# Nearest-neighbour message passing: earlier selection, and batch 1's norms as two fp32r products

## What was changed

Batch 0's fp32 norm product comes before the last channel tile of its Gram matrix, and its copy ahead of other work of ScalarE. GpSimd, not VectorE, makes the last context tail of batch 1. VectorE forms score rows 2 and 3 of batch 0 in one instruction, and makes the tail of batch 1's sums after choosing for row 2; ScalarE makes the head. Batch 1's norms are a product of head and one of tail in fp32r, issued after two row tiles of the last channel tile. GpSimd marks two rows per instruction, and waits for the tail of the sums before it starts the weight tails and activation tails. Both halves of the first product's tail are one instruction of VectorE.

```diff
...
         ident_bf = sb("ident_bf", [P, P], BF16)
-        ones = sb("ones", [P, P])
+        ones = sb("ones", [P, P], FP32R)
+        sum_head = sb("sum_head", [P, N], FP32R)
+        sum_tail = sb("sum_tail", [P, N], FP32R)
         taken_bf = sb("taken_bf", [P, P], BF16)
...
         def _(pool):
-            pool.memset(ones[:, :], 1.0).then_inc(consts_ready, 1)
+            pool.memset(ones[:, :].bitcast(FP32), 1.0).then_inc(consts_ready, 1)
             pool.memset(margin[:, :], -MARGIN).then_inc(consts_ready, 1)
...
+            def add_selves(b, r):
+                n = b * NT + r
+                first, step = n * N + r * P, N + P
+                own = left[:, :, :].rearrange("p n f -> p (n f)")[:, first:first + 2 * step]
+                own = own.rearrange("p (k f) -> p k f", f=step)[:, :, 0:P]
+                pool.wait_ge(left_ready, n + 2)
+                pool.tensor_tensor(own, own, taken_bf[:, :].rearrange("p (k f) -> p k f", k=1).to_broadcast([P, 2, P]),
+                                   ALU.add).then_inc(self_added, 2)
...
+            pool.wait_ge(xyz_tail_ready[1], CT - 1)
+            pool.wait_ge(xyz_head_ready[1], CT)
+            pool.tensor_tensor(xyz_tail[:, 1, CT - 1, :], xyz[:, 1, CT - 1, :],
+                               xyz_head[:, 1, CT - 1, :].bitcast(FP32), ALU.subtract).then_inc(last_xyz_tail_ready, 1)
             pool.wait_ge(squares_ready[1], 2)
...
             add_squares(0, 2, square_sums_ready[1])
-            add_self(0, 0)
+            add_selves(0, 0)
+            pool.wait_ge(sum_tail_ready, 1)
             wt_tails(0)
             first_tails(0)
-            add_self(0, 1)
-            add_self(0, 2)
-            add_self(0, 3)
+            add_selves(0, 2)
             first_tails(1)
-            add_self(1, 0)
+            add_selves(1, 0)
             form_rank(1, 0)
-            add_self(1, 1)
             add_self(1, 2)
...
                 cols = COPIED[r]
+                if (b, r) == (0, 0):
+                    se.wait_ge(ve_rank_ready[0], 1)
                 se.wait_ge(gram_done[b], ENDING.index(r) + 1)
...
+            def sum_heads():
+                se.wait_ge(square_sums_ready[1], 1)
+                se.activation(sum_head[:, :], squares[:, 1, 0, :], ACT.Copy).then_inc(sum_head_ready, 1)
...
             square(1, 0)
+            half_norms(0)
             square(1, 1)
+            own_copy(0, 3)
             own_copy(0, 0)
-            half_norms(0)
-            own_copy(0, 3)
             own_copy(0, 1)
...
             first_act(0)
+            sum_heads()
             first_act_heads(1)
             first_act(1)
+            for r in ENDING[:2]:
+                own_copy(1, r)
             half_norms(1)
-            for r in ENDING:
+            for r in ENDING[2:]:
                 own_copy(1, r)
...
+            def xyz_tail_pair(b, c):
+                ve.wait_ge(xyz_head_ready[b], c + 2)
+                ve.tensor_tensor(xyz_tail[:, b, c:c + 2, :], xyz[:, b, c:c + 2, :],
+                                 xyz_head[:, b, c:c + 2, :].bitcast(FP32),
+                                 ALU.subtract).then_inc(xyz_tail_ready[b], 2)
...
+            def sum_tails():
+                ve.wait_ge(sum_head_ready, 1)
+                ve.tensor_tensor(sum_tail[:, :], squares[:, 1, 0, :], sum_head[:, :].bitcast(FP32),
+                                 ALU.subtract).then_inc(sum_tail_ready, 1)
+            def form_ranks(b, r, count):
+                if r == 0:
+                    ve.wait_ge(norms_copied[b], 1)
+                    ve.wait_ge((gram_done if b == 0 else own_copied)[b], 1)
+                if r + count > 1:
+                    ve.wait_ge(mirror_done[b], r + count - 1)
+                if count == 1:
+                    ve.tensor_tensor(rank[:, b, r, :], gram[b][r][:, :], norms[:, b, :],
+                                     ALU.subtract).then_inc(ve_rank_ready[b], 1)
+                else:
+                    ve.tensor_tensor(rank[:, b, r:r + 2, :], pair[2 * b + r // 2][:, :, :],
+                                     norms[:, b:b + 1, :].to_broadcast([P, 2, N]),
+                                     ALU.subtract).then_inc(ve_rank_ready[b], 2)
...
                 if r in VE_ROWS[b]:
-                    if r == 0:
-                        ve.wait_ge(norms_copied[b], 1)
-                        ve.wait_ge(own_copied[b], 1)
-                    else:
-                        ve.wait_ge(mirror_done[b], r)
-                    ve.tensor_tensor(rank[:, b, r, :], gram[b][r][:, :], norms[:, b, :],
-                                     ALU.subtract).then_inc(ve_rank_ready[b], 1)
                     ve.wait_ge(ve_rank_ready[b], VE_ROWS[b].index(r) + 1)
...
             def t_tails(b, k):
-                for h in range(H):
-                    ve.wait_ge(t_head_ready[b], made(k, H, h + 1))
-                    ve.tensor_tensor(t_tail[:, b, h:NT:H, :], t_ps[b][h][:, :].rearrange("p (j o) -> p j o", j=TPB),
-                                     t_head[:, b, h:NT:H, :].bitcast(FP32), ALU.subtract).then_inc(t_tail_ready[b], 1)
+                ve.wait_ge(t_head_ready[b], made(k, H, H))
+                ve.tensor_tensor(t_tail[:, b, :, :].rearrange("p (j h) o -> p h j o", h=H),
+                                 pair[1 - b][:, :, :].rearrange("p h (j o) -> p h j o", j=TPB),
+                                 t_head[:, b, :, :].rearrange("p (j h) o -> p h j o", h=H).bitcast(FP32),
+                                 ALU.subtract).then_inc(t_tail_ready[b], H)
...
             add_squares(0, 2, square_sums_ready[0])
-            xyz_tails(1, range(CT))
-            for r in range(NT):
-                choose(0, r)
+            xyz_tail_pair(1, 0)
+            xyz_tails(1, [2])
+            form_ranks(0, 0, 1)
+            choose(0, 0)
+            form_ranks(0, 1, 1)
+            choose(0, 1)
+            form_ranks(0, 2, 2)
+            choose(0, 2)
+            sum_tails()
+            choose(0, 3)
+            form_ranks(1, 0, 1)
             choose(1, 0)
+            form_ranks(1, 1, 1)
             choose(1, 1)
+            form_ranks(1, 2, 1)
             choose(1, 2)
...
             def gram_tiles(b, c, tiles=range(NT)):
-                pe.wait_ge(xyz_tail_ready[b], c + 1)
+                if (b, c) == (1, CT - 1):
+                    pe.wait_ge(last_xyz_tail_ready, 1)
+                else:
+                    pe.wait_ge(xyz_tail_ready[b], c + 1)
                 for r in tiles:
...
-            def column_norms(b):
-                pe.wait_ge(square_sums_ready[b], 1)
-                pe.matmul(norms_ps[b][:, :], ones[:, :], squares[:, b, 0, :], start=True,
-                          stop=True).then_inc(norms_done[b], 1)
+            def first_column_norms():
+                pe.wait_ge(square_sums_ready[0], 1)
+                pe.matmul(norms_ps[0][:, :], ones[:, :].bitcast(FP32), squares[:, 0, 0, :], start=True,
+                          stop=True).then_inc(norms_done[0], 1)
+            def second_column_norms():
+                pe.wait_ge(sum_head_ready, 1)
+                pe.matmul(norms_ps[1][:, :], ones[:, :], sum_head[:, :], start=True, stop=False)
+                pe.wait_ge(sum_tail_ready, 1)
+                pe.matmul(norms_ps[1][:, :], ones[:, :], sum_tail[:, :], start=False,
+                          stop=True).then_inc(norms_done[1], 1)
...
             gram_tiles(0, 2)
-            gram_tiles(0, 3, ENDING[:1])
             pe.wait_ge(consts_ready, 5)
-            column_norms(0)
-            gram_tiles(0, 3, ENDING[1:])
+            first_column_norms()
+            gram_tiles(0, 3, ENDING)
             gram_tiles(1, 0, [0])
...
             gram_tiles(1, 2)
+            gram_tiles(1, 3, ENDING[:2])
             pe.wait_ge(ve_rank_ready[0], 3)
-            column_norms(1)
-            gram_tiles(1, 3, ENDING)
+            second_column_norms()
+            gram_tiles(1, 3, ENDING[2:])
             pe.wait_ge(wt_tail_ready, 1)
```

More of the change, by code:

```diff
@@ L113, in knn_message_passing @@
         xyz_tail_ready = [sem(f"xyz_tail_ready{b}") for b in range(B)]
+        last_xyz_tail_ready = sem("last_xyz_tail_ready")
         gram_done = [sem(f"gram_done{b}") for b in range(B)]
@@ L120, in knn_message_passing @@
         square_sums_ready = [sem(f"square_sums_ready{b}") for b in range(B)]
+        sum_head_ready = sem("sum_head_ready")
+        sum_tail_ready = sem("sum_tail_ready")
         norms_done = [sem(f"norms_done{b}") for b in range(B)]
```

## The computation

```python
sq = jnp.sum(xyz * xyz, axis=1)
d2 = sq[:, :, None] + sq[:, None, :] - 2.0 * jnp.einsum('bdn,bdm->bnm', xyz, xyz)
_, idx = jax.lax.top_k(-d2, 8)
for i in range(4):
    shortcut = points
    p = _lrelu(points)
    g = _group_point(p, idx_t)
    c = jnp.einsum('oi,bin->bon', w_center[i], p)
    gn = jnp.einsum('oi,bikn->bokn', w_neighbor[i], g)
    points = (c + gn.sum(axis=2)) / 9.0 + shortcut
# w_center and w_neighbor are the same array, of 2 layers
```

## Baseline

| | before |
|---|---|
| median of 3 runs | 79.3 us |
| profiled execution, its own time | 78.62 us |
| its span in the profile | 76.8 us |
| TensorE (PE) busy | 73.7 us, 96% |
| VectorE (DVE) busy | 60.2 us, 78% |
| ScalarE (ACT) busy | 46.4 us, 60% |
| GpSimd (POOL) busy | 17.4 us, 23% |

### One profiled run, no edit

One profiled execution on the slowest core, in us unless ns is written; L12 is line 12 of the kernel. 1 busy time (PEld: TensorE's weight loads), 2 busy tenths in 40 slices (PEclk: granted clock), 3 DMA queues, 4 the chain that ended last, 5 costly groups with the idle time before them and its releaser, 6 DMA issues.

```text
span 76.8 us, 1125 instructions
## 1 busy us (share of the span) xinstructions
PE 73.7 (96%) x412; PEld 62.8 (82%) x412; DVE 60.2 (78%) x99; ACT 46.4 (60%) x86; POOL 17.4 (23%) x29
## 2 busy tenths in 40 slices
PE   5999999999999999999999999999999999999970
PEld 4679969997999977788988888898888888988870
DVE  0079898999999999777699978779987768999440
ACT  6299999998756996956725073881409295410000
POOL 6200017799999780000000000000000000000000
PEclk9999999999999999999999999999999999999999
DMA  0998996003033633000000000000000000000734
GB/s 0 311 284 308 381 396 230 9 0 68 0 68 75 130 73 68 0 9 0 4 0 0 0 0 0 0 0 0 0 0 9 0 0 0 0 0 0 273 137 137
DMA packets 6757, 5.70 MB, mean 74 GB/s; under 512 B 4064, under 2 KB 4832, under 8 KB 6752
## 3 DMA queue, kind: packets, MB, share of 16 engines
q1 hardware_dynamic: 6752, 5.64, 23.6%
HBM read 3.67 MB, written 1.05 MB: 61 GB/s over the span
## 4 chain that ended last, share of the span: by engine, by line
PE 96%; DVE 0%; issue 0%
PE pair L525 39%; PE pair L450 19%; PE pair L513 14%; PE pair L489 7%; PE pair L518 7%; PE pair L549 4%; PE pair L472 2%; PE pair L466 2%; DVE feat L410 0%; PE pair L480 0%; PE pair L483 0%
## 5 line engine op out<-in xcount | busy, mean ns | idle before, releaser
L525 PE MATMUL pair<-mix,t_tail 128*128 128x512 f32 (+2 forms) x68 | 17.8, 383 | 0.0
L525 PE MATMUL pair<-mix,t_head 128*128 128x512 f32 (+2 forms) x68 | 17.6, 381 | 0.0
L525 PEld LDWEIGHTS pair<-mix,t_tail 128*128 128x128 f32 x68 | 12.4, 188 | 2.6 <-DVE t_tail L381 0.3
L525 PEld LDWEIGHTS pair<-mix,t_head 128*128 128x128 f32 x68 | 12.2, 188 | 2.3 <-issue 0.3
L292 ACT ACTIVATE act_head<-feat 128x512 fp32r<-128x512 f32 x12 | 7.5, 627 | 9.9 <-DVE feat L399 9.9
L513 PE MATMUL pair<-wt_parts,act_head 128*128 128x512 f32 x48 | 11.9, 391 | 0.0
L404 DVE TENSOR_TENSOR act_tail<-act,act_head 128x512 fp32r<-128x512 f32 x12 | 8.3, 692 | 3.9 <-ACT act L293 3.8
L450 PE MATMUL pair<-xyz_head 128*128 128x256 f32 (+1 forms) x32 | 10.8, 352 | 0.0
L513 PEld LDWEIGHTS pair<-wt_parts,act_head 128*128 128x128 f32 x48 | 8.8, 188 | 1.7
L285 ACT ACTIVATE t_head<-pair 128x512 fp32r<-128x512 f32 x12 | 6.5, 597 | 6.1 <-PE pair L518 6.1
L450 PE MATMUL pair<-xyz_tail,xyz_head 128*128 128x256 f32 (+1 forms) x32 | 9.8, 310 | 0.0
(11 more groups left out here) (50 smaller groups left out, 99.4 us busy)
## 6 DMA issues: line engine op xcount, KB each, us to landing
xyz<-ctx_dram SPq DMA_DIRECT2D x8, 256.0 KB, 4.4
feat<-x_dram SPq DMA_DIRECT2D x2, 512.0 KB, 7.7
out_dram<-feat SPq DMA_DIRECT2D x3, 256.0 KB, 2.0
wt<-wt_dram SPq DMA_DIRECT2D x1, 512.0 KB, 6.5
out_dram<-feat SPq DMA_DIRECT2D x1, 192.0 KB, 1.9
left_t<-left SPq DMA_TRANSPOSE x7, 2.5
out_dram<-feat SPq DMA_DIRECT2D x1, 64.0 KB, 1.6
```

The source lines that it names most:

```text
L525: mm = pe.matmul(ps[:, cols], part[:, b, m, t * P:(t + 1) * P], mix[:, b, m, cols], start=(start and m == 0), stop=(stop and m == NT - 1))
```

## Measured

Change in run time: +2.4%.

The changed kernel takes 80.89 us (median of 4 runs, 80.69 to 80.99) beside 79.1 us before (78.84 to 79.37, 4 runs): a ratio of 1.0241, 95% interval 1.0193 to 1.0289. It is slower by about 1.8 us.

The account below looks back on a forecast made before the run. TensorE was taken to bound the kernel: 0.39 us saved against about 0.85 us of waiting for tails, then later transposes delaying batch 1's mixing, so 0.8 to 1.3 us stay: 80.3 us, range 79.0 to 81.1.

Parts of the forecast that it names:

- The wait moves GpSimd's queue, and TensorE then waits for tails and `mix`: GpSimd's weight tails at 19.2 us, not 16.84; TensorE waits about 0.85 us; batch 1's mixing at 32.7 to 33.1.
- Selection some 0.6 us sooner, the first score row at 11.55 us, and so the tail of the sums made by 19.15: On VectorE: first score row at 11.55 us, not 12.19; at 2.1 us a row, sums' tail done about 19.15.
- The wait as the only delay of GpSimd: In GpSimd's queue: what is added is its wait, moving the weight tails from 16.84 to 19.2 us.
- The new order costs TensorE nothing ahead of the tails: On TensorE before the first activation tails: wanted at 22.55 us less the 0.39 saved, no added wait counted.
- The transposes stand in a line, 1.26 us each, behind marks that come in pairs: On SyncE: batch 1's third transpose goes out about 29.2 us, not 27.7; ScalarE gets it near 31.6, not 30.14.
- Two fp32r products save 0.39 us of TensorE, since TensorE bounds the kernel: Batch 1's norms: two fp32r matmuls of about 0.235 us replace one fp32 product of 0.86, saving about 0.39.
- The way to the other side, 78.9 us if TensorE never waits: Sums and tails early enough, or GpSimd's queue quicker: 0.39 us gain remains, 78.9 us; faster by over 1%: 0.05.

## Looking back

### Why the forecast of a slower kernel held, and which steps of it missed

The forecast was 80.3 us, slower by 1.2 us; it came to 80.89, slower by 1.8. **The main cause, as measured: GpSimd's single in-order queue, which makes the tails of the first products and marks the rows on their way to the 0/1 matrix `mix`, runs late, and TensorE stands for its tails and for `mix`.** GpSimd began the weight tails at 19.86 us and not 16.84. Two measurements show it:

- With a wait of 1.82 us in GpSimd's queue as the only change to the old kernel, the time was 80.99 us beside 79.02, ratio 1.0253 (1.0205 to 1.0301). A late GpSimd is enough for the whole loss.
- In the changed kernel, with the two things taken back that hold GpSimd, the wait and the marking of two rows per instruction, the time fell from 80.89 to 79.84 us, ratios 1.0241 (1.0193 to 1.0289) and 1.0134 (1.0081 to 1.0188). That is 1.05 of the 1.87 us between 80.89 and 79.02. With the fp32r norm products taken back too it fell to 79.45, and 0.43 us stayed with what was left of the change.

So the direction came true by the mechanism that was forecast, and the size in part by luck: the whole loss was put on the wait, and the wait alone, taken out, gave back 0.45 us (80.44). With no wait the forecast's account has 78.9 us.

The steps of the forecast:

- *The wait moves GpSimd's queue, and TensorE then waits for tails and `mix`.* Right, in place and order. The activation tails were forecast to end near 23.0 us and ended at 23.65; batch 1's mixing was to start at 32.7 to 33.1 and did at 33.91. TensorE's wait for the first activation tails was forecast at 0.85 us and came to some 0.4, as TensorE itself was late by then.
- *Selection some 0.6 us sooner, the first score row at 11.55 us, and so the tail of the sums made by 19.15.* Missed, and this is the mis-sized term. The first score row started at 12.21, and the tail of the sums, as late, was made by 19.78; the wait ends there. So the weight tails came 3.02 us late and not 2.4. The forecast let batch 0's norm product start as soon as it was put first; it had to wait 0.42 us for VectorE's sum of squares. Counted from the end of the third channel tile, the first score row started 2.4 us later in all four kernels with the old order, and 2.31, 2.07, 1.82 and 2.50 us later in the four with the new: 0.2 us sooner on average, 0.6 only in the one where the sums were there in time.
- *The wait as the only delay of GpSimd.* Missed, though with the wait in place it costs nothing more. GpSimd came to its first mark at 17.51 us and not 16.46, before it waited at all, and the mark of two rows took 0.29 us more. Not all of the 1.05 us is the new order: four kernels with it had that mark at 17.51, 17.28, 16.90 and 17.41, four with the old one at 16.46, 17.42, 16.89 and 16.92, which is 0.35 us on average. The context tail that GpSimd took over (1.30 us) isn't the reason, as GpSimd still stood 0.32 us for ScalarE's squares behind it. With the wait taken out the weight tails began at 17.91 us.
- *The new order costs TensorE nothing ahead of the tails.* Missed. The 0.42 us before batch 0's norm product (0.61, 0.17 and none in three other kernels with that order), and 0.34 us more for the copy of batch 1's norms, undo the saving of the fp32r products twice over in the profiled execution. TensorE came to the first products 0.78 us late and not 0.39 early.
- *The transposes stand in a line, 1.26 us each, behind marks that come in pairs.* It holds, and the price was left at that line. With single marks and without the wait the kernel took 79.84 us, with pairs and without the wait 80.44; by the times this difference is likely and not shown, as the intervals overlap.
- *Two fp32r products save 0.39 us of TensorE, since TensorE bounds the kernel.* The size was right, 0.47 us for 0.86. That TensorE time would come off the end was wrong. With 0.62 us of TensorE work left out of the old kernel and nothing added, it came down by 0.19 us, not told from zero. TensorE was busy 96% of the time and still not alone: in that run's profile the chain that ended last ran on VectorE from its first score row to the tails of the first product.
- *The way to the other side, 78.9 us if TensorE never waits.* No kernel of the change came near. The part that begins selection sooner, alone, took 79.45 us (ratio 1.0050), the fp32r products alone 80.43 (1.0143). In the first, VectorE stood 1.24 us for batch 1's norms, whose product was put later, and TensorE alone made the chain; in the second the tail of the sums lay in VectorE's own queue and moved everything behind it by 1.33 us.

Was the wait worth having? It is there so that VectorE's tail of the sums and GpSimd's tails don't run side by side, and that does cost: in the changed kernel 0.68 us for the tail of the sums behind the wait, and without it 0.90, with GpSimd's pair of tails 3.00 us for 2.54. But the wait costs GpSimd 1.68 us to save those 0.22 and 0.46. Taken out, it gave 80.44 us for 80.89; that these two times differ is likely from the traces, not shown by the times, whose intervals overlap.

The parts don't add up. The wait costs 1.97 us alone and 0.45 in place, where the pairs hold the same queue right behind it. Earlier selection (0.4 us) and fp32r products (1.4) cost 1.8 apart and 0.8 together; part of that may be that the tail of the sums took 1.40 us beside GpSimd's tails in the old order and 0.68 in the new one with single marks. The 0.43 us that stay with the earlier selection alone lie most likely in TensorE's waits for the early norm product and for batch 1's norms (0.61 and 0.18 us there); what these and the ordering of ScalarE's copies are worth by themselves was not tried.

### What to carry to other kernels

An engine at 96% can have company: before a matmul is shortened, look at how close behind the next chain arrives at the first point where they meet, and take the matmul out altogether as a test of what it is worth. Here VectorE's chain was so close that 0.62 us of matmuls left out gave 0.19. An engine at 23% that sits between two others in order is a path and not a reserve; a wait put at its head is paid by everything behind it. A product put first has to have its input by then: count from the engine that makes the input, not from the one that is free. And a wait against contention has to be priced against the contention: 1.7 us of standing still for half a microsecond of slower work.

### What the runs showed of the hardware

VectorE's subtraction of two SBUF operands (512 fp32 elements a partition) took 0.68 us with GpSimd idle, and 0.68, 0.90 and 1.40 us in three kernels where it overlapped GpSimd's subtractions; those took 2.54 us a pair alone and 3.00 to 3.04 beside it. VectorE's score rows, with one operand in PSUM, stayed at 0.68 beside the same work. The Trainium skill, GPSIMD Engine Reference, section "Specifications", states that GpSimd shares its SBUF interfaces with VectorE and contends with instructions that have two SBUF inputs; the traces agree. GpSimd lost about 0.5 us each time, and VectorE anything from nothing to 0.72 us; what decides that, no run here sorts out.

In four executions of kernels that are the same up to there, TensorE reached batch 0's norm product at 10.50 to 11.46 us. A single profile beside another can misjudge a change by that much. The difference lies in TensorE's first matmuls (512 columns every 0.43 us up to 6.3 us in the latest, 0.23 us in the earliest, with the granted clock shown as full in both) and not in when the context landed. A DMA transpose of a 128x512 bf16 tile held its queue for 1.19 to 1.28 us and landed 2.4 to 2.6 us after its issue as a rule, and 3.1 and 3.2 us after it once each in two executions.
